# Banded attention: softmax sums by TensorE from a slot mask, reciprocal taken from PSUM

## The chip, the cores and the metric

The kernel runs on all 8 cores of one Trainium2 chip, as one program. The metric is device time in microseconds (us) of the slowest core; smaller is better. The engines are TensorE (PE in the profile; PEld is its weight load), VectorE (DVE), ScalarE (ACT), GpSimd (POOL) and SyncE (SP).

## The reference

A chain of twelve steps on x (2 sequences of 1024 tokens, width 128): feed-forward and expert steps around four attentions. The change lies in one of them, the attention within a band of 128 positions, with a slope for each of 16 heads of width 8:

```python
scores = jnp.einsum('bhqd,bhkd->bhqk', q, k) / math.sqrt(HEAD_DIM)
...
scores = scores + pos_diff[None, None, :, :] * slopes[None, :, None, None]
...
mask = (col > row) | (col <= row - WINDOW)
...
scores = jnp.where(mask[None, None, :, :], neg, scores)
probs = jax.nn.softmax(scores, axis=-1)
out = jnp.einsum('bhqk,bhkd->bhqd', probs, v)
out = out.transpose(0, 2, 1, 3).reshape(B, S, D_MODEL)
return out @ wo.T + bo
```

## The kernel before

Each core works through one sequence of 1024 tokens; the stages follow each other, each a block of five instruction queues. The stage at hand is done in full by every core.

`window_attention` (L1722) loads weights, masks and slopes while it normalises, `window_inputs` (L1744) makes queries, keys and values, and `window_chunks` (L1821) does the attention. It is this last function that changes. It goes through 8 chunks of 128 queries (`PER_B`), each with four rows (`ROWS`) of four heads (`SLOTS`). A chunk sees two blocks of 128 keys, its own and the one before; the first chunk sees one. The heads of a row are the slots h = 0 to 3, each with 32 of TensorE's rows or columns.

A row s goes through these steps:

- TensorE, `scores` (L1911): four matmuls into banks 0 to 3. They wait until VectorE has read the row before from these banks.
- VectorE, `bias_and_max` (L1978): four custom operations that add the slopes, write `biased` to SBUF and keep the maximum (`low`), each with a small read of the accumulator.
- ScalarE, `exponentials` (L2032): four exponentials from `biased` to `expd` with `accum_out`, which gives the sum over the keys in `sums`, each followed by a read of the accumulator.
- TensorE, `turn` (through `nc_t`, L355): eight transposes of `expd` into banks 4 and 5. They wait for the exponentials and for both copies of the row before.
- VectorE and ScalarE, `copy_turned` (L1988, L2040): bank 4 by the one, bank 5 by the other, into `probsT`.
- TensorE, `times_v` (L1939): eight products, 32 columns wide, of `vals` (values masked to one slot, made by GpSimd, L1890) with `probsT`. They add up over the four rows and two blocks in bank 6 or 7, columns 0 to 127, with features on the partitions and queries along the bank.

Once in a chunk the sums become factors. VectorE takes the reciprocal of the 16 sums of a query (L1995) and spreads it to 128 columns (L1998). TensorE turns that into columns 128 to 255 of bank 6 or 7 (in `finish`), ScalarE copies it to SBUF (L2046), and VectorE multiplies the products by it into `yT` (L2005).

The order on each queue is written out by hand in the `tile` functions. With s the row at hand, TensorE's queue holds scores of row s + 2, turn of s, value products of s - 1; VectorE's holds bias and maximum of s + 2, copy of s; ScalarE's holds the exponentials of s + 1, copy of s. The steps of a chunk's end are put into the first two rows of the next one: TensorE's `finish` behind the first turn, ScalarE's `copy_inverse` behind the first copy, VectorE's `finish` behind the copy of row 1. `later` gives the row some steps ahead, across chunks. Semaphores with `ahead` start at that count, which SyncE adds as the stage is set up.

`slot_cols` [P, SLOTS, P], from the host, is 1 where a column's head has that place among the rows of its slot, else 0. GpSimd uses it as the mask for `vals`.

## Time and profile before

| | us |
|---|---|
| three runs: median (lowest to highest) | 1374.51 (1372.36 to 1375.93) |
| the profiled execution | 1377.05 |
| its span on the slowest core (3) | 1375.3 |
| spans of the other cores | 1356.6 to 1372.4 |
| mean granted TensorE clock, die 0 and die 1 | 0.930, 0.933 |
| busy: TensorE, weight loads, VectorE, ScalarE, GpSimd | 1186.0, 963.3, 925.7, 699.7, 438.2 |

The span is the time from the first to the last instruction of one core. Busy shares are means over stages with different limits, so the stage of the change is read by itself, from its own stretches, waits and timeline. A matmul's end in the records is modelled; distances between starts are the firmer numbers. In a row of the timeline, what stands in brackets is how long the engine was idle before it and what ended that; "issue" is a gap for which the profile shows no wait. An f32 matmul that is no transpose has two records, with a weight load each.

### The profile page before, as it was taken

The numbers are of one execution on the slowest core, as the hardware profiler recorded it, in microseconds if no ns is written. First come the engines' busy times: TensorE is split into PE (matmuls) and PEld (weight loads), VectorE is DVE, ScalarE is ACT, GpSimd is POOL, SyncE is SP. The second block draws the span as 40 slices with busy tenths as digits, with TensorE's granted clock in tenths as the row PEclk, the third lists the DMA queues.
The fourth block names the chain that finished last, engine by engine and source line by source line (L and its number), as shares of the span: only waits on it lengthen the run. The fifth ranks groups of instructions, "written<-read, shape, count | busy, mean of one in ns | idle before, by whom it ended". The sixth has DMA issues, their size and how long they took to land. (4 is left out here: it accounts for less than half of the span.)

```text
span 1375.3 us, 21019 instructions; the slowest of 8 cores (1356.6 to 1375.3 us)
## 1 busy us (share of the span) xinstructions
PE 1186.0 (86%) x7513; PEld 963.3 (70%) x7513; DVE 925.7 (67%) x1845; ACT 699.7 (51%) x1362; POOL 438.2 (32%) x408
## 2 busy tenths in 40 slices
PE   7798899987888999898399999689889969999776
PEld 6466688854566887676277777667667658888775
DVE  3454788778867887688455455568787955555478
ACT  3204566568985665664232322266578743433354
POOL 0111244213213541264343343127366620000053
PEclk9789999997999999999599999889999989999968
DMA  1103510020036000341100000033213020000030
GB/s 44 47 2 86 174 66 0 1 92 2 2 99 183 27 1 1 92 124 34 69 1 2 1 1 1 2 92 123 74 51 124 1 98 1 1 2 1 1 125 5
DMA packets 35480, 63.76 MB, mean 46 GB/s; under 512 B 6792, under 2 KB 17288, under 8 KB 35120
## 3 DMA queue, kind: packets, MB, share of 16 engines
q1 hardware_dynamic: 35376, 62.42, 14.3%
q8 instruction: 60, 0.98, 0.3%
q14 instruction: 44, 0.36, 0.1%
HBM read 62.11 MB, written 0.29 MB: 45 GB/s over the span
## 5 line engine op out<-in xcount | busy, mean ns | idle before, releaser
L1439 PE MATMUL banks<-moe_a_xn_high,moe_a_w_up_high 128*128 128x512 f32 x256 | 103.5, 404 | 9.5 <-DVE moe_a_combT L627 4.3
L1441 PE MATMUL banks<-moe_a_xn_high,moe_a_w_up_low 128*128 128x512 f32 x256 | 102.9, 402 | 0.0
L1440 PE MATMUL banks<-moe_a_xn_low,moe_a_w_up_high 128*128 128x512 f32 x256 | 102.7, 401 | 0.0
L1053 ACT ACTIVATE moe_a_silu<-banks 128x512 f32<-128x512 f32 x96 | 57.4, 598 | 75.0 <-PE banks L1441 74.7
L1053 ACT ACTIVATE moe_b_silu<-banks 128x512 f32<-128x512 f32 x96 | 57.4, 598 | 73.5 <-PE banks L1441 73.0
L1073 DVE TENSOR_TENSOR moe_a_full<-moe_a_silu,banks 128x512 f32<-128x512 f32 x96 | 65.7, 685 | 41.0 <-ACT moe_a_silu L1053 37.6
L1073 DVE TENSOR_TENSOR moe_b_full<-moe_b_silu,banks 128x512 f32<-128x512 f32 x96 | 65.7, 685 | 39.0 <-ACT moe_b_silu L1053 36.0
L1077 DVE TENSOR_TENSOR moe_a_hidden_low<-moe_a_full,moe_a_hidden_high 128x512 fp32r<-128x512 f32 x96 | 86.1, 897 | 0.2 <-ACT moe_a_hidden_high L1060 0.2
L1077 DVE TENSOR_TENSOR moe_b_hidden_low<-moe_b_full,moe_b_hidden_high 128x512 fp32r<-128x512 f32 x96 | 85.2, 888 | 0.2 <-ACT moe_b_hidden_high L1060 0.2
L1439 PE MATMUL banks<-moe_b_xn_high,moe_b_w_up_high 128*128 128x512 f32 x192 | 78.2, 407 | 7.8 <-DVE moe_b_combT L627 4.4
L1439 PE MATMUL banks<-moe_a_hidden_high,moe_a_w_down_high 128*128 128x512 f32 x160 | 66.4, 415 | 18.3 <-DVE moe_a_hidden_low L824 8.4
L105 PE MATMUL banks<-ident 128*128 128x128 f32 x388 | 66.1, 320 | 16.4 <-PEq L75 10.0
L1440 PE MATMUL banks<-moe_b_xn_low,moe_b_w_up_high 128*128 128x512 f32 x192 | 77.2, 402 | 0.0
L1441 PE MATMUL banks<-moe_b_xn_high,moe_b_w_up_low 128*128 128x512 f32 x192 | 77.0, 401 | 0.0
L105 PEld LDWEIGHTS banks<-ident 128*128 128x128 f32 x388 | 59.2, 230 | 18.9 <-issue 13.3
L1439 PEld LDWEIGHTS banks<-moe_a_xn_high,moe_a_w_up_high 128*128 128x128 f32 x256 | 50.0, 195 | 21.6 <-POOL moe_a_w_up_low L1135 4.8
L2032 ACT ACTIVATE window_chunks_expd<-window_chunks_biased,window_chunks_low 128x256 f32<-128x256 f32 (+1 forms) x128 | 63.1, 528 | 0.3 <-DVE window_chunks_low L1978 0.2
L1441 PE MATMUL banks<-moe_a_hidden_high,moe_a_w_down_low 128*128 128x512 f32 x160 | 63.2, 395 | 0.0
L1440 PE MATMUL banks<-moe_a_hidden_low,moe_a_w_down_high 128*128 128x512 f32 x160 | 63.2, 395 | 0.0
L1060 ACT CAST moe_b_hidden_high<-moe_b_full 128x512 fp32r<-128x512 f32 x96 | 58.8, 613 | 7.8 <-DVE moe_b_full L1073 7.8
L1060 ACT CAST moe_a_hidden_high<-moe_a_full 128x512 fp32r<-128x512 f32 x96 | 58.8, 613 | 6.8 <-DVE moe_a_full L1073 6.7
L1439 PE MATMUL banks<-moe_b_hidden_high,moe_b_w_down_high 128*128 128x512 f32 (+1 forms) x128 | 50.0, 391 | 9.8 <-DVE moe_b_hidden_low L1077 4.2
(533 smaller groups left out, 3344.3 us busy)
## 6 DMA issues: line engine op xcount, KB each, us to landing
moe_a_weight<-weights_by_expert SPq DMA_DIRECT2D x24, 512.0 KB, 9.9
moe_b_weight<-weights_by_expert SPq DMA_DIRECT2D x16, 512.0 KB, 9.3
moe_a_raw_up<-in_moe_up SPq DMA_DIRECT2D x2, 1024.0 KB, 11.8
moe_a_raw_down<-in_moe_down SPq DMA_DIRECT2D x2, 1024.0 KB, 13.6
window_slope<-in_win_slope SPq DMA_DIRECT2D x1, 2048.0 KB, 9.5
moe_b_raw_up<-in_moe_up SPq DMA_DIRECT2D x2, 1024.0 KB, 10.8
moe_b_raw_down<-in_moe_down SPq DMA_DIRECT2D x2, 1024.0 KB, 12.8
moe_a_raw_up<-in_moe_up SPq DMA_DIRECT2D x3, 512.0 KB, 8.4
```

The source lines that it names most:

```text
L105: pe.matmul(chip.psum[:, 7, 3 * P:4 * P], chip.ident[:, :], chip.ident[:, :], start=True, stop=True)
L1053: act.activation(silu[:, k % 2, :], up_slot(k, 0), ACT.Silu).then_inc(silu_done, 1)
L1060: act.copy(hidden[0][:, (k - 1) % HB, :], full[:, (k - 1) % 2, :]).then_inc(high_done, 1)
L1073: dve.tensor_tensor(full[:, k % 2, :], silu[:, k % 2, :], up_slot(k, 1), ALU.mult).then_inc(full_done, 1)
L1077: dve.tensor_tensor(hidden[1][:, k % HB, :], full[:, k % 2, :], hidden[0][:, k % HB, :].bitcast(F32), ALU.subtract).then_inc(low_done, 1)
L1439: pe.matmul(out, w_high, x_high, start=first, stop=False)
L1440: pe.matmul(out, w_high, x_low, start=False, stop=False)
L1441: return pe.matmul(out, w_low, x_high, start=False, stop=last)
L2032: act.activation(expd[r % 2][:, h, blocks_of(first), :], biased[r % 2][:, h, blocks_of(first), :], ACT.Exp, bias=low[:, r % 2, h:h + 1], s ...
```

## The change

The sums are no longer made by ScalarE. `times_v` issues for each value product a second product with the same moving data and `slot_cols[:, r, rows]` as weights, into columns 128 to 255 of the same bank, so that the sum of each head stands there once for each of its 8 features, already with features on the partitions. VectorE takes the reciprocal of these 128x128 sums straight from PSUM into one buffer `inverseT`, then multiplies. Gone are `accum_out`, the 128x16 reciprocal and its spread, the turn of the inverse, its copy by ScalarE, and the semaphores `spread_done`, `inverse_turned` and `inverse_copied`. `place` is renamed `turned_place`.

```diff
@@ -1828,10 +1828,7 @@
         expd = [st.sb(f"expd{p}", [P, SLOTS, 2, P]) for p in range(2)]
         probsT = [st.sb(f"probsT{p}", [P, 2, SLOTS, P]) for p in range(2)]
         low = st.sb("low", [P, 2, SLOTS])
-        sums = st.sb("sums", [P, 2, H])
-        inverse = st.sb("inverse", [P, H])
-        spread_inv = [st.sb(f"spread_inv{p}", [P, H, DH0]) for p in range(2)]
-        inverseT = st.sb("inverseT", [P, 2, P])
+        inverseT = st.sb("inverseT", [P, P])
         prepared_v = st.sem("prepared_v")
         scores_done = st.sem("scores_done", ahead=2 * ROWS)
         biased_done = st.sem("biased_done", ahead=2)
@@ -1840,8 +1837,7 @@
         own_ready = st.sem("own_ready", ahead=1)
         other_ready = st.sem("other_ready", ahead=1)
         used = st.sem("used", ahead=2 * ROWS)
-        inverse_done, spread_done = st.sem("inverse_done"), st.sem("spread_done", ahead=1)
-        inverse_turned, inverse_copied = st.sem("inverse_turned", ahead=2), st.sem("inverse_copied")
+        inverse_done = st.sem("inverse_done")
         y_done = st.sem("y_done", ahead=2)
         block = st.block()
         psum = chip.psum
@@ -1871,7 +1867,7 @@

             return psum[:, 0:SLOTS, P if first else 0:2 * P]

-        def place(first, a, h):
+        def turned_place(first, a, h):
             return (h // 2, h % 2) if first else (a, h)

         def half_of(buf, first, half):
@@ -1919,7 +1915,7 @@
                 pe.wait_ge(other_ready, s + 1)
                 for a in range(1 if first else 2):
                     for h in range(SLOTS):
-                        bank, col = place(first, a, h)
+                        bank, col = turned_place(first, a, h)
                         mm = nc_t(pe, psum[:, 4 + bank, col * P:(col + 1) * P], expd[r % 2][:, h, 1 - a, :], chip)
                 mm.then_inc(turned, 1)

@@ -1934,18 +1930,15 @@
                 blocks = 1 if first else 2
                 for a in range(blocks):
                     for h in range(SLOTS):
-                        half, col = place(first, a, h)
+                        half, col = turned_place(first, a, h)
                         rows = slice(32 * h, 32 * h + 32)
-                        mm = pe.matmul(psum[rows, 6 + p, 0:P], vals[p][:, a, r, rows], probsT[r % 2][:, half, col, :],
-                                       start=(r == 0 and a == 0), stop=(r == ROWS - 1 and a == blocks - 1), skip_group_check=True)
+                        for place, columns in ((slice(0, P), vals[p][:, a, r, rows]), (slice(P, 2 * P), slot_cols[:, r, rows])):
+                            mm = pe.matmul(psum[rows, 6 + p, place], columns, probsT[r % 2][:, half, col, :],
+                                           start=(r == 0 and a == 0 and place.start == 0), stop=(r == ROWS - 1 and a == blocks - 1), skip_group_check=True)
                 mm.then_inc(used, 1)

             def finish(b, c, p, first):
-                n = b * PER_B + c
                 times_v(b, c, p, ROWS - 1, first)
-                pe.wait_ge(spread_done, n + 2)
-                nc_t(pe, psum[:, 6 + p, P:2 * P], spread_inv[p][:, :, :].rearrange("p h e -> p (h e)"),
-                     chip).then_inc(inverse_turned, 1)

             def tile(b, c, p, first, second, last):
                 if first:
@@ -1987,22 +1980,14 @@
                 dve.wait_ge(used, s + 7)
                 dve.tensor_copy(half_of(probsT[r % 2], first, 0), half_of_bank(first, 0)).then_inc(own_ready, 1)

-            def invert(b, c, p):
-
-                n = b * PER_B + c
-                dve.wait_ge(exp_done, (n + 1) * ROWS * SLOTS + 2 * SLOTS)
-                dve.wait_ge(spread_done, n + 1)
-                dve.reciprocal(inverse[:, :], sums[:, p, :]).then_inc(inverse_done, 1)
-                dve.wait_ge(inverse_done, n + 1)
-                dve.wait_ge(inverse_turned, n + 1)
-                dve.tensor_copy(spread_inv[p][:, :, :], inverse[:, :].unsqueeze(2).to_broadcast([P, H, DH0])).then_inc(
-                    spread_done, 1)
-
             def finish(b, c, p):
                 n = b * PER_B + c
                 dve.wait_ge(used, (n + 3) * ROWS)
-                dve.wait_ge(inverse_copied, n + 1)
-                dve.tensor_tensor(chip.yT[:, bass.ts(n, P)], psum[:, 6 + p, 0:P], inverseT[:, p, :],
+                if n > 0:
+                    dve.wait_ge(y_done, n + 2)
+                dve.reciprocal(inverseT[:, :], psum[:, 6 + p, P:2 * P]).then_inc(inverse_done, 1)
+                dve.wait_ge(inverse_done, n + 1)
+                dve.tensor_tensor(chip.yT[:, bass.ts(n, P)], psum[:, 6 + p, 0:P], inverseT[:, :],
                                   ALU.mult).then_inc(y_done, 1)

             def tile(b, c, p, first, second, last):
@@ -2016,7 +2001,6 @@
                     copy_turned(b, c, p, r, first)
                     if r == 1 and not first:
                         finish(b, c - 1, 1 - p)
-                invert(b, c, p)
                 if last:
                     finish(b, c, p)

@@ -2030,20 +2014,13 @@
                 act.wait_ge(turned, s + 1)
                 for h in range(SLOTS):
                     act.activation(expd[r % 2][:, h, blocks_of(first), :], biased[r % 2][:, h, blocks_of(first), :], ACT.Exp,
-                                   bias=low[:, r % 2, h:h + 1], scale=-1.0,
-                                   accum_out=sums[:, p, h * ROWS + r:h * ROWS + r + 1]).then_inc(exp_done, 1)
+                                   bias=low[:, r % 2, h:h + 1], scale=-1.0).then_inc(exp_done, 1)

             def copy_turned(b, c, p, r, first):
                 s = (b * PER_B + c) * ROWS + r
                 act.wait_ge(turned, s + 3)
                 act.wait_ge(used, s + 7)
                 act.copy(half_of(probsT[r % 2], first, 1), half_of_bank(first, 1)).then_inc(other_ready, 1)
-
-            def copy_inverse(b, c, p):
-                n = b * PER_B + c
-                act.wait_ge(inverse_turned, n + 3)
-                act.wait_ge(y_done, n + 1)
-                act.copy(inverseT[:, p, :], psum[:, 6 + p, P:2 * P]).then_inc(inverse_copied, 1)

             def tile(b, c, p, first, second, last):
                 if first:
@@ -2053,10 +2030,6 @@
                     if ahead:
                         exponentials(*ahead)
                     copy_turned(b, c, p, r, first)
-                    if r == 0 and not first:
-                        copy_inverse(b, c - 1, 1 - p)
-                if last:
-                    copy_inverse(b, c, p)

             tile_loop(act, tile)
```

## Rows read from the trace of the kernel before

**Rows 1.** Busy us (count) of PE, PEld, DVE, ACT, POOL; then PEclk, DMA.

```profile
316.00:326.00 10.00, 9.53 (x65) 6.02 (x66) 7.94 (x47) 9.83 (x47) 3.66 (x3) 0.50 0.01 2
326.00:336.00 10.00, 8.60 (x105) 5.80 (x104) 8.62 (x38) 9.21 (x35) 2.51 (x2) 0.89 0.01 2
346.00:356.00 10.00, 8.14 (x116) 5.88 (x114) 9.04 (x42) 10.00 (x38) 2.52 (x2) 1.00 0.01 2
```

**Rows 2.** Waits from 316 to 392 us: total us, times, longest.

```profile
PEld banks L355 <- ACT window_chunks_expd L2032: 14.0, 20, 1.2
```

**Rows 3.** Timeline of one row at full clock: start us, us, engine, line, operation.

```profile
349.93 0.60 ACT L2040 COPY window_chunks_probsT<-banks 128x512 f32<-128x512 f32 x1
...
350.39 0.55 ACT L2032 ACTIVATE window_chunks_expd<-window_chunks_biased,window_chunks_low 128x256 f32<-128x256 f32 x1
...
350.64 0.86 PEld L355 LDWEIGHTS banks<-ident,window_chunks_expd 128*128 128x128 f32 x8 [0.82 <-ACT window_chunks_expd L2032]
...
350.80 0.23 ACT L2032 ACTIVATION_READ_ACCUMULATOR window_chunks_expd<-window_chunks_biased,window_chunks_low 128x1 f32 x1
...
350.89 0.53 ACT L2032 ACTIVATE window_chunks_expd<-window_chunks_biased,window_chunks_low 128x256 f32<-128x256 f32 x1
...
351.66 0.38 PEld L1939 LDWEIGHTS banks<-window_chunks_probsT,window_chunks_vals 128*32 128x32 f32 x16 [0.17 <-issue]
...
352.24 0.19 PEld L1911 LDWEIGHTS banks<-window_k_split,window_q_split 32*128 32x128 f32 x4 [0.20 <-issue]
...
352.68 0.42 DVE L1978 CUSTOM_DVE_ANT_0 window_chunks_biased<-banks,window_slope 128x256 f32<-128x256 f32 x1 [0.21 <-PE banks L1911]
```

**Rows 4.** The same timeline, VectorE: bias, copy, multiply, and the next chunk's start.

```profile
345.29 0.42 DVE L1978 CUSTOM_DVE_ANT_0 window_chunks_biased<-banks,window_slope 128x256 f32<-128x256 f32 x1
...
346.32 0.42 DVE L1978 CUSTOM_DVE_ANT_0 window_chunks_biased<-banks,window_slope 128x256 f32<-128x256 f32 x1
...
346.71 0.69 DVE L1988 COPY window_chunks_probsT<-banks 128x512 f32<-128x512 f32 x1
...
349.26 0.68 DVE L1988 COPY window_chunks_probsT<-banks 128x512 f32<-128x512 f32 x1
...
349.87 0.28 DVE L2005 TENSOR_TENSOR y_features<-banks,window_chunks_inverseT 128x128 f32<-128x128 f32 x1
...
350.20 0.42 DVE L1978 CUSTOM_DVE_ANT_0 window_chunks_biased<-banks,window_slope 128x256 f32<-128x256 f32 x1
...
355.25 0.42 DVE L1978 CUSTOM_DVE_ANT_0 window_chunks_biased<-banks,window_slope 128x256 f32<-128x256 f32 x1
```

**Rows 5.** The same timeline, TensorE's weight loads around the turn of the inverse.

```profile
347.18 0.14 PEld L355 LDWEIGHTS banks<-ident,window_chunks_spread_inv 128*128 128x128 f32 x1 [0.20 <-issue]
...
347.44 0.19 PEld L1911 LDWEIGHTS banks<-window_k_split,window_q_split 32*128 32x128 f32 x4
```

**Rows 6.** Groups of VectorE's instructions by form: busy us, mean ns.

```profile
L2995 DVE RECIPROCAL features_inverse<-features_inverse 128x16 f32<-128x16 f32 x8 | 2.0, 253 | 0.3
...
L1995 DVE RECIPROCAL window_chunks_inverse<-window_chunks_sums 128x16 f32<-128x16 f32 x8 | 1.9, 243 | 0.0
...
L323 DVE RECIPROCAL norm_rstd<-norm_std 128x8 f32<-128x8 f32 x4 | 0.8, 203 | 4.8 <-ACT norm_std L337 4.8
```

**Rows 7.** L1939 in 0.03 us (PE, PEld busy, count); retention's L1609 in the timeline.

```profile
351.66:351.69 0.03, 0.03 (x4) 0.03 (x4) 1.00 0.00 0
...
84.14 0.80 PEld L1609 LDWEIGHTS banks<-retention_chunks_probs,retention_chunks_vals 128*32 128x32 f32 x16 [0.36 <-DVE retention_chunks_probs L1643]
```

**Rows 8.** Timeline of TensorE's weight loads at half clock, first chunk.

```profile
321.64 0.20 PEld L1939 LDWEIGHTS banks<-window_chunks_probsT,window_chunks_vals 128*32 128x32 f32 x8 [0.33 <-issue]
...
322.24 0.29 PEld L1911 LDWEIGHTS banks<-window_k_split,window_q_split 32*128 32x128 f32 x4 [0.39 <-DVE window_chunks_low L1978]
```

**Rows 9.** Timeline of the stage's end.

```profile
394.78 0.65 PE L1939 MATMUL banks<-window_chunks_probsT,window_chunks_vals 128*32 128x128 f32 x16 [0.21 <-DVE window_chunks_probsT L1988]
...
396.09 0.29 DVE L2005 TENSOR_TENSOR y_features<-banks,window_chunks_inverseT 128x128 f32<-128x128 f32 x1 [0.94 <-ACT window_chunks_inverseT L2046]
```

## Prediction

> **What bounds the kernel now.** I looked first at the spans of the eight cores, which lie within 1.4% of each other, so that one core stands for all; the rows are of the slowest, core 3. The change touches one stage, the banded attention from 313 to 396 us, so I read the busy time of each engine in stretches of it. In the first stretch TensorE is at half clock (1.2 GHz) and nearly always busy; in the next the clock rises (mean 0.89, so up to about 328 us at half); from there on ScalarE is busy all the time, VectorE 90% and TensorE 81% [rows 1]. The list of waits says the same from the other side: the turns of the exponentials wait 14.0 us, in 20 places, for ScalarE's exponentials [rows 2]. ScalarE is the bound in all chunks at full clock.
>
> The timeline gives the steps. A chunk of four rows takes 355.25 - 345.29 = 9.96 us [rows 4]. On ScalarE an exponential is followed 0.41 us after its start by its accumulator read and 0.09 us later by the next exponential; the copy of a turned half leads by 0.46 us to the next exponential [rows 3]. A row is 4 x 0.49 + 0.46 = 2.43 us (0.50 in the rows shown, 0.49 over the row), and four rows with the small copy of the inverse make the 9.9 us.
>
> TensorE, from one weight load to the next kind's: turn to value products 351.66 - 350.64 = 1.02, value products to scores 352.24 - 351.66 = 0.58 [rows 3], scores to turn 0.40 when nothing else is late (0.19 us of loads, and the 0.20 us gap that each change of shape shows) [rows 3]. That is 2.00 us a row. VectorE: bias and maximum, 346.71 - 345.29 = 1.42; copy 349.87 - 349.26 = 0.61; last multiply 350.20 - 349.87 = 0.33 [rows 4]; the 128x16 reciprocal 0.24 a chunk [rows 6], and the spread behind it. There is a third limit, a circle through both, since each queue is in fixed order: a turn, the value products behind it (1.02 later), the scores behind those (+0.58), VectorE's sight of the scores (352.68 - 352.24 = 0.44), bias and maximum (1.42), VectorE's copy until TensorE may turn again (0.69 and about 0.1; ScalarE's 0.60 copy at 349.93 lets the turn load at 350.64) [rows 3, 4]. It spans two rows: (1.02 + 0.58 + 0.44 + 1.42 + 0.79) / 2 = 2.13 us a row. ScalarE's 2.43 is the longest, which is why only it shows.
>
> **What goes.** 128 accumulator reads: 0.09 us each of ScalarE's pitch, as an exponential could start where the read starts (0.41 after the last); 4 x 0.09 = 0.37 us a row. ScalarE's row falls to 2.06, a chunk to 8.3 us. The small copy of the inverse goes with it. TensorE loses one turn a chunk, 347.44 - 347.18 = 0.26 us [rows 5]. VectorE loses the 128x16 reciprocal and the spread. Two semaphores fewer are counted up at the stage's start by SyncE; they are not those that TensorE first waits for, so nothing.
>
> **What comes, TensorE.** Each value product gets a second product with the same moving data and the slot mask as weights: 8 more a row (4 in the first chunk), 240 in all. Eight f32 products are 16 loads and 16 matmuls in the records. Four of each start within 0.03 us [rows 7], and 16 loads take 0.38 us [rows 3]; in the retention stage, where the products alternate between two 32-column groups instead of four, 16 loads take 0.80 us [rows 7]. So the column groups work side by side, and a round of four costs (0.80 - 0.38) / 4 = 0.107 us. Sixteen more records in four groups are four rounds: +0.44 us a row, at half clock +0.21 us a round. The unknown is whether four groups stay side by side: the new order is product and sum of one group, then of the next, so four records in a row, not two, go to one group. Below, +0 is excluded, as all four groups are full already; above, two groups side by side give 12 more rounds (1.3 us a row). I take four: today a record already starts ahead of an earlier one, since the two records of the first product go to one group and yet four groups start together [rows 7].
>
> **What comes, VectorE.** A 128x128 reciprocal from PSUM in each chunk. The trace has none. Reciprocals of 8 and 16 elements take 203 and 243 or 253 ns: 5.0 to 6.2 ns an element [rows 6], so 0.80 to 0.94 us; at the pace of the 512-element copy (0.69 us, 1.05 ns an element and fixed cost in it) it would be 0.36. I take 0.87, as the rows of the same operation are nearer than a copy, and keep 0.36 and 1.0. With 0.05 us of wait on its own result and the 0.33 of the multiply, VectorE has 1.26 us in one piece between the copy of row 1 and the next bias. Behind it stand that bias (the next chunk's first row), the exponentials of ScalarE and the next scores of TensorE. Its waits are no matter: the value products of the chunk before ended a row earlier, and the earlier multiply is its own.
>
> **The sum.** TensorE's row: 0.40 + 1.02 + 1.02 = 2.44 us, a chunk 9.76. The circle: (1.02 + 1.02 + 0.44 + 1.42 + 0.79) / 2 = 2.35. VectorE's chunk: 4 x 2.03 + 1.26 = 9.38. ScalarE's: 8.3. So TensorE takes the place of ScalarE at 2.44, and VectorE has 0.41 us to spare a row. Its 1.26 us piece delays the next bias by 0.85; the circle gives back 2 x 0.09 of it, the rest, 0.66 us, is paid by all. A chunk: 9.76 + 0.66 = 10.42 against 9.96, +0.46. About 60 us, six chunks, run at full clock: +2.8 us. Before that the four rows of the first chunk gain two rounds of 0.21 each (four products in place of eight; the row is TensorE's there, the value products giving way to scores after 322.24 - 321.64 = 0.60 us, the 0.39 ahead of the scores being put down to VectorE but hardly longer than the 0.33 that the change of shape costs here [rows 8]), 1.7 us, less the 0.26 of the turn [rows 5]: +1.4. At the end 396.09 - 394.78 = 1.31 us from the last value products to the last multiply [rows 9] become 0.65 + 0.44 + 0.05 + 0.87 + 0.05 = 2.06, +0.75, while the last two rows' eight exponentials, where ScalarE still leads, give -0.7: zero. Together +4.2 us. The profiled execution took 1377.05 us (its span 1375.3), 2.5 above the median 1374.51; it would become 1381.3, and the median 1378.7. Range of this case: 1375.5 to 1382, from the reciprocal (0.80 to 1.0 us: -0.4 to +0.8) and 0.1 us either way in the change of shape, 24 rows (2.4 us).
>
> **The rivals.** (1) The reciprocal runs at a copy's pace, 0.36 us: the piece is 0.75 us and delays by 0.16 after what there is to spare; a chunk is 9.9 us, the stage +0.6 with the first chunk's part: 1375. For it: nothing but the absence of a wide reciprocal in the trace. (2) Faster, the other side: the sums cost TensorE's queue nothing. The place is the gap in which TensorE now waits for ScalarE, 0.82 us ahead of the turn at 350.64, 0.2 of it change of shape [rows 3]. This needs rounds that are not full, so that the sums fit between the products; then the circle stays 2.13, VectorE leads with 4 x 2.03 + 1.26 = 9.4 us a chunk, six chunks give -3.4, and with a short reciprocal -6: 1368 to 1371. It decides once the sums add less than about 0.15 us to TensorE's row. Against it: 0.38 to 0.80 us for four and two groups, an exact doubling. (3) Late starts: each group's four records hold up the next group by one round, 11 rounds for 8: +0.32 us a row more, TensorE's row 2.76, a chunk 11.1, six of them +7, the first chunk about +3.5: +10.6, 1385. (4) Two groups at once: the value products take 0.15 + 16 x 0.107 = 1.86 us, the row 3.3, the chunk 13.3, and the stage gains 3.3 x 6 and 6 or 7 in the first rows: +26, 1400. For it: no row here has four records in a row for one group. (5) Strict order of starts: 25 rounds for the 32 records, since only the last of a group's four runs beside the first of the next; 4.2 to 4.3 us a row, +56 us, 1430. Against it: the four starts in 0.03 us [rows 7].
>
> The Trainium skill, "TensorE: Matmul & The Clock Gate", Part 3, says that packed matmuls start and end strictly in program order; that is rival 5, and the trace disagrees: by that rule today's 16 records would start over 8 rounds, 0.86 us, and they are loaded in 0.38 [rows 3]. The same page speaks of a queue 64 deep from which weight loads are pulled ahead, which bears on rivals 3 and 4 (32 records with their loads fill 64 places) and is shown by no row here beyond 16.
>
> **Chances.** Forecast case 0.44; (1) 0.12; (2) 0.08; (3) 0.14; (4) 0.17; (5) 0.05. A measurement of this kernel tells about 0.3% (4.1 us) from no change. The forecast case lies at that line, half of it above: slower 0.14 + 0.17 + 0.05 + 0.22 = 0.58, and a little from the unknown of a loop that no trace has shown yet, 0.59; same 0.12 + 0.22 - 0.01, 0.32; faster 0.09. The forecast is +4.2 us, 1378.7. The range leaves out (5) and most of (2), and reaches to (4): 1371 to 1401; the forecast case alone is 1375.5 to 1382.
>
> **What would show it.** Right: ScalarE idle some 20% of the stage, waiting for VectorE's maximum; no accumulator reads; 32 loads in some 0.8 us for a row's value products; a reciprocal of 0.8 to 0.95 us; turns no longer released by ScalarE; a chunk of 10.3 to 10.6 us. Wrong: 32 loads in over 1.1 us (rivals 3 to 5), a reciprocal under 0.5 us (rival 1), a chunk under 9.9 us (rival 2), or a stage that differs by the clock: at half clock a two-block row gains 0.86 us and not 0.44, so an earlier or later rise of the clock moves the sum by about 0.4 us a row.

## The result and the profile after

The changed kernel took 1381.54 us in the median of six runs, the kernel before 1374.7 beside it: a ratio of 1.0043, interval 1.0028 to 1.0058, so slower by some 0.4%, about 5.9 us. Two of the six executions of the changed kernel, at 1408.78 and 1485.47 us, had a lower clock granted to some of the cores; such executions are left out of every ratio, and where they were many, with times up to 8% apart for one and the same kernel, the kernels below are read by chunk and stage, which did not scatter. The forecast was 1378.7 us and slower. Timed once more, on another chip, the ratio was 1.0048 (1.0018 to 1.0078).

The page of the profiled execution (1381.86 us), its first lines:

```profile
span 1379.8 us, 21792 instructions; the slowest of 8 cores (1365.2 to 1379.8 us)
## 1 busy us (share of the span) xinstructions
PE 1197.8 (87%) x7985; PEld 976.8 (71%) x7985; DVE 927.3 (67%) x1837; ACT 689.8 (50%) x1226; POOL 437.6 (32%) x408
```

TensorE has 11.8 us more than before, ScalarE 9.9 less. The stage by stretches, on core 1 (columns as in [rows 1]):

```profile
316.00:326.00 10.00, 8.39 (x68) 5.61 (x68) 6.50 (x43) 8.00 (x24) 5.28 (x4) 0.50 0.01 2
326.00:336.00 10.00, 9.41 (x159) 7.04 (x161) 9.80 (x45) 8.85 (x21) 2.52 (x2) 1.00 0.01 2
346.00:356.00 10.00, 9.46 (x176) 7.44 (x170) 9.03 (x39) 8.73 (x20) 2.53 (x2) 1.00 0.01 2
```

In the last row ScalarE, busy all the time in [rows 1], is down to 8.73 and TensorE up from 8.14 to 9.46; VectorE has not moved. The waits from 316 to 396 us, which answer to [rows 2]:

```profile
DVE window_chunks_biased L1971 <- PE banks L1907: 7.7, 16, 0.8
...
PEld banks L1907 <- DVE window_chunks_low L1971: 6.5, 11, 1.3
...
ACT window_chunks_expd L2016 <- DVE window_chunks_low L1971: 4.4, 9, 0.7
...
PEld banks L355 <- ACT window_chunks_expd L2016: 3.8, 10, 0.4
```

TensorE's long wait for the exponentials, 14.0 us in 20 places, is 3.8 in 10. VectorE now waits for TensorE's scores, and TensorE and ScalarE for VectorE. The timeline shows where. Two rows with the chunk's end between them, answering to [rows 3] and [rows 4] (start, us, engine, line):

```profile
349.29 0.19 PEld L1907 LDWEIGHTS banks<-window_k_split,window_q_split 32*128 32x128 f32 x4 [0.20 <-issue]
...
349.61 0.86 PEld L355 LDWEIGHTS banks<-ident,window_chunks_expd 128*128 128x128 f32 x8
...
350.63 0.18 PEld L1936 LDWEIGHTS banks<-window_chunks_probsT,window_chunks_vals 128*32 128x32 f32 x8 [0.17 <-issue]
350.63 0.45 PE L1936 MATMUL banks<-window_chunks_probsT,window_chunks_vals 128*32 128x128 f32 x8
...
350.77 0.26 PEld L1936 LDWEIGHTS banks<-window_chunks_probsT,window_slot_cols 128*32 128x32 f32 x8
...
350.88 0.42 PE L1936 MATMUL banks<-window_chunks_probsT,window_slot_cols 128*32 128x128 f32 x8
...
350.99 0.28 PEld L1936 LDWEIGHTS banks<-window_chunks_probsT,window_chunks_vals 128*32 128x32 f32 x8
...
351.21 0.28 PEld L1936 LDWEIGHTS banks<-window_chunks_probsT,window_slot_cols 128*32 128x32 f32 x8
...
351.23 1.71 ACT L2016 ACTIVATE window_chunks_expd<-window_chunks_biased,window_chunks_low 128x256 f32<-128x256 f32 x4
...
351.68 0.19 PEld L1907 LDWEIGHTS banks<-window_k_split,window_q_split 32*128 32x128 f32 x4 [0.20 <-issue]
...
351.72 0.95 DVE L1988 RECIPROCAL window_chunks_inverseT<-banks 128x128 f32<-128x128 f32 x1
...
352.70 0.29 DVE L1990 TENSOR_TENSOR y_features<-banks,window_chunks_inverseT 128x128 f32<-128x128 f32 x1
...
352.91 0.41 DVE L1971 CUSTOM_DVE_ANT_0 window_chunks_biased<-banks,window_slope 128x256 f32<-128x256 f32 x1
...
354.40 1.71 ACT L2016 ACTIVATE window_chunks_expd<-window_chunks_biased,window_chunks_low 128x256 f32<-128x256 f32 x4 [0.68 <-DVE window_chunks_low L1971]
...
354.42 0.19 PEld L1907 LDWEIGHTS banks<-window_k_split,window_q_split 32*128 32x128 f32 x4 [0.54 <-DVE window_chunks_low L1971]
...
355.04 0.86 PEld L355 LDWEIGHTS banks<-ident,window_chunks_expd 128*128 128x128 f32 x8 [0.43 <-ACT window_chunks_expd L2016]
...
357.11 0.19 PEld L1907 LDWEIGHTS banks<-window_k_split,window_q_split 32*128 32x128 f32 x4 [0.20 <-issue]
...
359.49 0.19 PEld L1907 LDWEIGHTS banks<-window_k_split,window_q_split 32*128 32x128 f32 x4 [0.20 <-issue]
```

The first row is TensorE's alone: 351.68 - 349.29 = 2.39 us, with no wait for another engine. Its parts are scores to turn 0.32, turn to value products 1.02, value products and sums to the next scores 1.05. Then VectorE has its piece, from 351.72 to 352.91, and the next two rows take 2.74 and 2.69 us; the fourth is 2.38 again. The chunk is 359.49 - 349.29 = 10.20 us, against 9.96. ScalarE's exponentials have a pitch of 0.40 us, four in 1.71, and no reads.

Two measures serve from here on. The chunk is the distance between the scores of a row and those of the same row a chunk later, at full clock; from one chunk to the next it differs by 0.02 us at most in nearly all cases. The stage's length goes from the first load of the scores to the end of the last multiply, as the mean of the eight cores, since the clock rises in it at another moment on each core. It is 82.7 us before (cores 82.1 to 83.1) and 84.3 after (83.7 to 85.3).

### The profile page after: what moved, and what is told of

Its sections match the earlier page's. It is cut to its first block and busy times, and to the rows that moved or that the text cites. A ratio compares the mean times of both kernels' runs of the same rounds, so it can differ in the third digit from the quotient of the medians.

```text
span 1379.8 us, 21792 instructions; the slowest of 8 cores (1365.2 to 1379.8 us)
## 1 busy us (share of the span) xinstructions
PE 1197.8 (87%) x7985; PEld 976.8 (71%) x7985; DVE 927.3 (67%) x1837; ACT 689.8 (50%) x1226; POOL 437.6 (32%) x408
## 5 line engine op out<-in xcount | busy, mean ns | idle before, releaser
L1077 DVE TENSOR_TENSOR moe_b_hidden_low<-moe_b_full,moe_b_hidden_high 128x512 fp32r<-128x512 f32 x96 | 85.3, 889 | 0.2 <-ACT moe_b_hidden_high L1060 0.2
L1439 PE MATMUL banks<-moe_b_hidden_high,moe_b_w_down_high 128*128 128x512 f32 (+1 forms) x128 | 50.1, 391 | 11.1 <-DVE moe_b_hidden_low L1077 5.4
L1441 PEld LDWEIGHTS banks<-moe_a_xn_high,moe_a_w_up_low 128*128 128x128 f32 x256 | 50.1, 196 | 11.1
## 6 DMA issues: line engine op xcount, KB each, us to landing
moe_b_raw_up<-in_moe_up SPq DMA_DIRECT2D x2, 1024.0 KB, 11.2
```

The lines of the kernel that those rows point to most:

```text
L1077: dve.tensor_tensor(hidden[1][:, k % HB, :], full[:, k % 2, :], hidden[0][:, k % HB, :].bitcast(F32), ALU.subtract).then_inc(low_done, 1)
L1439: pe.matmul(out, w_high, x_high, start=first, stop=False)
L1441: return pe.matmul(out, w_low, x_high, start=False, stop=last)
```

## The experiments

**The kernel before, without accumulator reads.**

```diff
-                                   bias=low[:, r % 2, h:h + 1], scale=-1.0,
-                                   accum_out=sums[:, p, h * ROWS + r:h * ROWS + r + 1]).then_inc(exp_done, 1)
+                                   bias=low[:, r % 2, h:h + 1], scale=-1.0).then_inc(exp_done, 1)
```

> The kernel before with the exponentials' accum_out removed and nothing else; the sums are set to one, so the softmax stays undivided (this part is left out). Theory A (after the reads are gone the two-row circle of TensorE and VectorE is next, 2.1 to 2.2 us a row): a chunk of 8.7 to 8.9 us instead of 9.96, stage 76 to 77 us instead of 82.7, total about 1368. Rival (the reads were hidden, VectorE or TensorE held the row anyway): chunk over 9.7 us, total within 2 us of before.

The sums are set to one ahead of the loop, by a line that the diff leaves out, so this kernel leaves out the division. The stage took 74.5 us, a chunk 8.62 (scores at 345.31 and 353.93):

```profile
345.31 0.19 PEld L1911 LDWEIGHTS banks<-window_k_split,window_q_split 32*128 32x128 f32 x4
...
351.81 1.72 ACT L2033 ACTIVATE window_chunks_expd<-window_chunks_biased,window_chunks_low 128x256 f32<-128x256 f32 x4
...
353.93 0.19 PEld L1911 LDWEIGHTS banks<-window_k_split,window_q_split 32*128 32x128 f32 x4
```

So the reads did bound the kernel, and taking them alone is worth 8.2 us of the stage. The four rows take 2.15 us in the mean, where the circle of the prediction has 2.13: with ScalarE faster, the circle shows. Stage and chunk came out below both expected ranges (76 to 77 and 8.7 to 8.9 us). The ratio, 1.0045 (0.9982 to 1.0107), says nothing either way; the cores with a granted clock of 0.926 or more do: their mean span was 1357.0 us, that of such cores of the kernel before beside it 1365.0.

**The kernel before, with the sums made beside the products, unused.**

```diff
-                        mm = pe.matmul(psum[rows, 6 + p, 0:P], vals[p][:, a, r, rows], probsT[r % 2][:, half, col, :],
-                                       start=(r == 0 and a == 0), ...
+                        for part, columns in ((slice(0, P), vals[p][:, a, r, rows]), (slice(2 * P, 3 * P), slot_cols[:, r, rows])):
+                            mm = pe.matmul(psum[rows, 6 + p, part], columns, probsT[r % 2][:, half, col, :],
+                                           start=(r == 0 and a == 0 and part.start == 0), ...
```

> The kernel before with the second products added (slot mask as weights, into columns of the bank that nobody reads); everything else, the accumulator reads too, as before. Theory A (TensorE's row of 2.36 us lies just under ScalarE's 2.43): chunk 10.0 to 10.2 us, first chunk +1.4 us, stage 84.5 to 86 us, total +2 to +3 us, 1377. Rival B (most of the loss of the change is the reciprocal, the sums are hidden in the gap ahead of the turn): chunk 9.96, stage +1.4 from the first rows alone. Rival C (denser TensorE work costs time elsewhere in the program, outside this stage): stages outside longer by 3 us or more than those of a kernel without the sums.

The sums go to columns 256 to 383 of the bank, which nobody reads. The stage took 84.6 us, a chunk 10.15. Rows of 2.19, 2.61, 2.45 and 2.71 us became 2.39, 2.61, 2.45 and 2.71: TensorE's 2.39 shows in the one row in which ScalarE was quicker than that, and ScalarE hides the sums in the other three. The ratio, 1.001 (0.9947 to 1.0074), says nothing of the total; what this kernel costs outside the stage, its rival C, is taken up further down. The 32 loads are those of the changed kernel:

```profile
349.98 0.18 PEld L1940 LDWEIGHTS banks<-window_chunks_probsT,window_chunks_vals 128*32 128x32 f32 x8 [0.17 <-issue]
350.11 0.26 PEld L1940 LDWEIGHTS banks<-window_chunks_probsT,window_slot_cols 128*32 128x32 f32 x8
...
351.02 0.19 PEld L1911 LDWEIGHTS banks<-window_k_split,window_q_split 32*128 32x128 f32 x4 [0.20 <-issue]
```

**The changed kernel, four groups' products first, then four groups' sums.**

```diff
                 for a in range(blocks):
-                    for h in range(SLOTS):
-                        ...
-                        for place, columns in ...
+                    for part in range(2):
+                        for h in range(SLOTS):
+                            ...
+                            columns = slot_cols[:, r, rows] if part else vals[p][:, a, r, rows]
```

> The changed kernel with the products of a block issued first for all four groups and then the four sums, so that at most two records in a row go to one group. Theory A (four groups stay side by side in either order): the 32 loads of a row's value products take the same 0.85 us and the total is that of the changed kernel, 1380.5, within 1 us. Rival (the four records in a row to one group cost a round or more): loads shorter by 0.1 us or more a row, total 3 us or more lower.

The stage took 83.5 us, a chunk 10.13, a row of TensorE's 2.35. Four records in a row for one group cost 0.04 us a row: the groups do run beside each other in the order of the change too, with a trifle of the hold that rival 3 puts at 0.32. The two rows behind VectorE's piece do not shorten in sum (2.77 and 2.65 us, where they were 2.74 and 2.69), so a chunk gains only 0.07 us. The ratio, 1.0062 (0.9998 to 1.0125), is that of the unchanged order within its interval.

**The changed kernel again.**

> The changed kernel once more, for a second trace of all eight cores and a narrower ratio. Its first trace shows this stage only 1.5 us longer than before in the mean of the cores, but the total 5.6 us longer. Theory A (the stage's 1.5 us is all that the change does, the rest is where the clock's steps fall in the other stages): the other stages together scatter by 3 us or more between the two traces of the same kernel, and the ratio comes out nearer 1.001 to 1.003. Rival C (the change costs some 4 us outside the stage): the other stages repeat their sum within 1 us and the ratio stays at 1.004.

The stage took 84.2 us. The medians, 1412.22 us and 1393.2 for the kernel before beside it, and a trace whose mean core took 1385.8 us do not decide between its two theories.

**A copy in the reciprocal's place.**

```diff
-                dve.reciprocal(inverseT[:, :], psum[:, 6 + p, P:2 * P]).then_inc(inverse_done, 1)
+                dve.tensor_copy(inverseT[:, :], psum[:, 6 + p, P:2 * P]).then_inc(inverse_done, 1)
```

> The changed kernel with VectorE's 128x128 reciprocal replaced by a copy from PSUM of the same size (the division is left out). Read from the stage's length at full clock, mean of the cores: 84.2 us with the reciprocal. Theory A (VectorE's one piece stands in a queue on which TensorE waits, and all that goes beyond its spare time is paid in every chunk): the piece shrinks by 0.65 us, a chunk falls from 10.2 to TensorE's 4 x 2.39 = 9.56 to 9.7 us, the stage to 79.5 to 80.5. Rival D (TensorE alone is the bound, the piece is hidden): stage over 83.

This kernel leaves out the division. The stage took 80.2 us, a chunk 9.57, which is four rows of 2.39. The groups of instructions by form give the copy at 282 ns:

```profile
L1988 DVE COPY window_chunks_inverseT<-banks 128x128 f32<-128x128 f32 x8 | 2.3, 282 | 1.3 <-PE banks L1936 1.3
```

With 0.28 in place of 0.95 us VectorE's piece vanishes behind TensorE's row; so the slow rows, 10.20 - 9.57 = 0.63 us a chunk, are the reciprocal's.

**Half of the sums left out,** those of the second block.

```diff
-                        for place, columns in (...):
+                        for place, columns in (...)[:2 - a]:
```

> The changed kernel with the sums of one of the two key blocks left out (the sums are incomplete), so that the value products of a row have 4 products less. Theory A: two rounds of 0.107 us less on TensorE, row 2.18; the two-row circle and VectorE's 9.5 us a chunk then lead: chunk 9.6 to 9.9 us, stage 81 to 82 (84.2 in the changed kernel). Rival D (TensorE alone): chunk 8.7, stage 78. Rival B (the reciprocal alone is the loss): stage over 83.5.

The stage took 81.0 us, a chunk 9.74. The value products with the sums took 350.07 - 349.26 = 0.81 us:

```profile
349.26 0.18 PEld L1936 LDWEIGHTS banks<-window_chunks_probsT,window_chunks_vals 128*32 128x32 f32 x8 [0.17 <-issue]
...
350.07 0.19 PEld L1907 LDWEIGHTS banks<-window_k_split,window_q_split 32*128 32x128 f32 x4 [0.20 <-issue]
```

That is 0.24 below the 1.05 of all sums and 0.23 above the 0.58 of none [rows 3]: a block's sums, two rounds, cost 0.12 us a round.

**The reciprocal in two halves, one row apart, and the multiply a row behind them.**

```diff
-                    if r == 1 and not first:
-                        finish(b, c - 1, 1 - p)
+                    if r in (1, 2) and not first:
+                        invert(b, c - 1, 1 - p, r - 1)
+                    if r == 3 and not first:
+                        multiply(b, c - 1, 1 - p)
```

> The changed kernel with VectorE's work at a chunk's end in three pieces: half of the reciprocal behind the copy of row 1, the other half behind that of row 2, the multiply behind that of row 3. VectorE does some 0.15 us more in all. Theory A (a piece costs only what it has over VectorE's spare time of 0.36 us a row): pieces of 0.5, 0.5 and 0.3 us are nearly hidden, chunk 9.6 to 9.9 us, stage 81 to 82. Rival E (it is VectorE's total of work that counts, not where it stands): stage as in the changed kernel or longer, 84 to 85.

`finish` is split into `invert`, for 64 columns, and `multiply`; their bodies are not shown. The stage took 80.7 us, a chunk 9.57, the same as with the copy and just under the range expected, though two halves at 0.55 us are longer together than the whole at 0.95. What costs is the piece in one place, not VectorE's work.

**Both edits together,** as they stand in the two diffs: four by four, and in pieces.

> Both edits together: the products of a block for all four groups ahead of the four sums (0.7 us less in the stage's trace than the changed kernel), and VectorE's end of a chunk in three pieces. Theory A: stage 80 to 81.5 us, which is 1 to 2.5 us under the kernel before (82.7), total 0 to 2 us under it. Rival E: stage 83.5.

The stage took 79.8 us, a chunk 9.41, four rows of 2.35. The ratio was 1.0001 (0.9955 to 1.0047).

**The kernel before again, the reciprocal made twice, and the last version again.** The second doubles the suspected cost:

```diff
+                dve.reciprocal(spare[:, :], psum[:, 6 + p, P:2 * P])
                 dve.reciprocal(inverseT[:, :], psum[:, 6 + p, P:2 * P]).then_inc(inverse_done, 1)
```

> The kernel before once more, unchanged, for a second trace of it. It says how far a stage's length moves between two executions of one kernel. Theory A (the stage's +1.5 us of the mean core is the change's own): the stage of the windows is again 82.7 us, within 0.5, while the stages outside it move by 2 us or more in sum, as the clock's steps fall elsewhere. Theory B (stage lengths scatter by as much as the change moved them): the stage comes out at 83.5 us or more.

> The kernel after, with the reciprocal of the whole 128x128 product made once more into a spare tile ahead of the real one. Theory A (VectorE's piece is paid nearly in full at each chunk's end, as TensorE's row has no slack beside it): 0.95 us more on each of 7 inner chunks and once more at the stage's end, so the stage is 84.2 + 8 x 0.95 = 91.8 us at most, 90 to 92. Theory B (the piece is two thirds covered by the row that runs beside it, as forecast): 84.2 + 7 x 0.63 + 0.95 = 89.6 us or less, 87.5 to 89.9. If the piece costs nothing: under 86 us.

> The version with four groups' products ahead of four groups' sums and the reciprocal in two halves spread over three rows, timed once more. Theory A (what the stage gains reaches the end): the stage is 79.8 us as before, 2.9 us under the kernel before's 82.7, and the time is 0 to 3 us under that of the kernel before, ratio 0.998 to 1.000. Theory B (the stage's gain is lost in the stages that follow, as a part of the change's loss came from them): the stage is the same, and the ratio 1.000 to 1.003.

The kernel before had a stage of 82.6 us and a chunk of 9.96, as in its first trace: the 1.6 us of the stage are the change's own. With two reciprocals the stage took 90.9 us, in theory A's range, and most chunks 11.02. The timeline:

```profile
346.74 0.95 DVE L1989 RECIPROCAL window_chunks_spare<-banks 128x128 f32<-128x128 f32 x1
...
347.61 0.89 DVE L1990 RECIPROCAL window_chunks_inverseT<-banks 128x128 f32<-128x128 f32 x1
...
348.54 0.29 DVE L1992 TENSOR_TENSOR y_features<-banks,window_chunks_inverseT 128x128 f32<-128x128 f32 x1
...
350.25 0.19 PEld L1908 LDWEIGHTS banks<-window_k_split,window_q_split 32*128 32x128 f32 x4 [1.35 <-DVE window_chunks_low L1972]
```

The second reciprocal starts 0.87 us after the first; TensorE's wait grows from 0.54 to 1.35, by 0.81, and the chunk by the same. What is added in this place is paid nearly in full, 0.82 of 0.87 us; what TensorE's row covers is used up by the first reciprocal.

The last version, timed again, had a stage of 79.6 us and a ratio of 0.9978 (0.994 to 1.0015). In its timeline TensorE goes from row to row without a wait:

```profile
346.00:356.00 10.00, 10.00 (x204) 7.83 (x192) 9.70 (x42) 9.49 (x23) 2.53 (x2) 1.00 0.02 3
```

It is quicker than the kernel before by 3 us in the stage, in both traces. That the whole is quicker is not shown: the interval reaches over one, and the cores with a granted clock of 0.926 or more took 1365.9 us in the mean, against 1366.2 for those of the kernel before beside it. Most of what the stage gains is lost outside it.

**The changed kernel a third time.**

> The changed kernel once more, unchanged, timed against the kernel before and with another trace. Its stage of the windows is 1.5 to 1.7 us longer than before's (84.3 against 82.7 and 82.6), its time was 5.9 us longer. Theory A (the time outside the stage moved by chance, as the clock's steps fell otherwise in other stages): the stage is 84.3 us again within 0.5, and the ratio comes out nearer to what the stage alone gives, 1.0005 to 1.0025. Theory B (the change costs time outside the stage too): the stage is the same, the ratio 1.003 to 1.006 again, and the mean core's span lies 4 us or more above before's 1365.8.

The stage took 84.4 us and the mean core's span 1371.8, 6.0 above that of the kernel before; the ratio was 1.0048. Theory B holds: the loss is real, and most of it lies outside the stage.

## Why the prediction was right or wrong

The sign and the likeliest case were right; the forecast of +4.2 us lies 1.7 below the 5.9 measured. But the sum is made of other parts than those that were forecast.

**The bound was read rightly.** ScalarE is idle 13% of the last stretch and not 20%, since its rows were forecast by pitch and the records count each instruction to its end; the mark that mattered is there for the most part: it releases the turns in 10 places, 3.8 us together, and at full clock once a chunk, in the row behind VectorE's piece (0.43 us). Three variants split the change, in the stage's length and in the chunk:

| | stage, us | chunk, us |
|---|---|---|
| before | 82.7 | 9.96 |
| without reads | 74.5 | 8.62 |
| changed, a copy for the reciprocal | 80.2 | 9.57 |
| changed | 84.3 | 10.20 |

Dropping the reads gives 8.2 us. The sums on TensorE take 5.7 of them (less the little that goes with the old inverse), and the reciprocal another 4.1. The remainder is +1.6. The shares hold in this order: with the reads left in, the same sums cost 84.6 - 82.7 = 1.9 us.

**TensorE's row: 2.44 forecast, 2.39 measured.** The four groups did run side by side: 1.05 us from value products to scores, where 1.02 was forecast and rivals 3, 4 and 5 wanted 1.3 to 2.8 us. The mis-sized term is scores to turn. I took 0.40, with 0.20 of gap for a change of shape; it is 0.32. In [rows 3] that stretch could not be seen bare, as the turn was waiting for ScalarE. A bare one was at hand at half clock, in the timeline of the kernel before, behind the scores at 322.24:

```profile
320.08 0.29 PEld L1911 LDWEIGHTS banks<-window_k_split,window_q_split 32*128 32x128 f32 x4 [0.38 <-issue]
...
322.75 0.71 PEld L355 LDWEIGHTS banks<-ident,window_chunks_expd 128*128 128x128 f32 x4 [0.22 <-issue]
```

It has 0.22 us of gap, where at the same clock the value products have 0.33 [rows 8] and the scores behind them 0.38, as at 320.08. The gap of this pair of shapes is the smallest of the three; at full clock it is 0.32 - 0.19 = 0.13 us, and I had carried over that of another pair. Four rows of 0.05 are the 0.2 us by which the chunk was forecast too long.

**VectorE's piece: right in its price, not quite in its parts.** The reciprocal took 0.95 us against 0.87, inside the bounds kept; the whole piece 352.91 - 351.72 = 1.19 against 1.26. I had the delay at 0.66 a chunk; the two late rows show 0.35 + 0.30 = 0.65 over 2.39. Rival 1, a reciprocal at a copy's pace, was wrong: a copy of that shape took 0.28 us. Rival 2 was wrong as well, though its mechanism came near in the unused sums beside the old kernel: there they cost 0.2 us of a chunk of 9.96, as three of four rows hid them. The change takes that cover away itself, together with the reads.

**The chunk: 10.42 forecast, 10.20 measured,** so six chunks give +1.5 and not +2.8.

**The first chunks: +1.4 forecast, some +0.1 measured** (1.6 of the stage less 1.5 of six chunks, the end giving nothing). The row at half clock did grow as forecast, by two rounds of 0.21:

```profile
322.14 0.29 PEld L1907 LDWEIGHTS banks<-window_k_split,window_q_split 32*128 32x128 f32 x4 [0.38 <-issue]
...
324.73 0.29 PEld L1907 LDWEIGHTS banks<-window_k_split,window_q_split 32*128 32x128 f32 x4 [0.38 <-issue]
```

That is 2.59 us, where it was 2.16 (from 320.08 to 322.24 in the trace of before; the line of the start stands above, that of the end in [rows 8]). But on this core the clock was at full from 326.0 us, 11.1 after the first load of scores; on the core that I had read it was 15.0 after it. The prediction named that as what would move its sum, by 0.4 us a row. The moment scatters from core to core, from 7.2 to 16.0 us, but it moves with the kernel as well. Counted from the first load of the scores, in the mean of the cores, the clock was at full after:

| | us | cores |
|---|---|---|
| before | 12.7 | 16, two traces |
| without reads | 14.8 | 8 |
| sums beside the products, unused | 10.2 | 8 |
| changed | 11.0 | 24, three traces |

On the cores where it came after 11.0 to 11.2 us the stage is 82.1 us before and 84.3 changed, 2.2 apart; on those near 14 us it is 83.0 and 85.4. So at an equal moment the change costs 2.2 to 2.4 us, of which the first chunks have 0.7 to 0.9, and the clock, which rises earlier beside it, gives most of that back. The prediction had named this but put it at nothing in its sum. Why the clock rises earlier no run here tells.

**The end: zero forecast, near zero.** The last products to the last multiply, which answers to [rows 9]:

```profile
396.66 0.23 PEld L1936 LDWEIGHTS banks<-window_chunks_probsT,window_chunks_vals 128*32 128x32 f32 x8
...
397.88 0.96 DVE L1988 RECIPROCAL window_chunks_inverseT<-banks 128x128 f32<-128x128 f32 x1 [1.27 <-PE banks L1936]
...
398.87 0.29 DVE L1990 TENSOR_TENSOR y_features<-banks,window_chunks_inverseT 128x128 f32<-128x128 f32 x1
```

398.87 - 396.66 = 2.21 us, 0.15 over the 2.06 forecast and 0.90 over the 1.31 of before. Yet from the scores of the last row to the end of the multiply it is 9.04 us against 9.13: the last rows' exponentials give it back, as forecast.

**What the sum left out.** It holds the stage alone: +4.2 forecast there, +1.6 measured, a miss of 2.6 us. The step that failed with the greater weight is the silent one, that nothing outside the stage changes. The mean core spends, in two traces of the kernels before and changed and one of the last version (a further trace of each of the latter two, with 1385.8 and 1387.5 us for the mean core, is left aside):

| us, mean of 8 cores | before | changed | last version |
|---|---|---|---|
| ahead of the stage | 308.9, 308.6 | 311.5, 309.8 | 307.2 |
| the stage | 82.7, 82.6 | 84.3, 84.4 | 79.6 |
| behind it | 974.1, 974.6 | 976.9, 977.7 | 976.7 |
| span | 1365.8, 1365.8 | 1372.7, 1371.8 | 1363.4 |

Behind the stage are some 3 us more, with a standard error of about 0.9 from the cores' scatter; ahead of it 2, within the scatter. There is no one place: the largest share (1.0 us) lies in the stretch that holds `gla_chunks`, whose length varies between about 242 and 245 us from core to core, and there in its opening, ahead of the loop: a standstill of all computing engines of 3.0 us in the mean before is 4.2 in the changed kernel.

The executions without a trace narrow it down. The first column has the mean span of the cores with a granted clock of 0.926 or more, less that of the kernel before beside it; the second is the first less the change in the stage's length. Standard errors are 0.7 to 1.1 us. (The chip on which the copy, half of the sums and the pieces were timed is left aside, since the kernel before has only 14 such cores there; the last version comes out there at +1.0 outside the stage, with an error of 1.2.)

| us over the kernel before | span | outside the stage |
|---|---|---|
| without reads | -8.0 | +0.2 |
| sums beside the products, unused | +3.7 | +1.8 |
| changed, again and a third time | +3.3, +4.0 | +1.7, +2.4 |
| changed, four by four | +3.1 | +2.3 |
| last version, again | -0.3 | +2.8 |

Every kernel with the second products pays some 2 us outside the stage, the one with the unused sums too, which has the buffers, semaphores and accumulator reads of the kernel before; for that one alone the 1.8 us are about two standard errors. The kernel without reads, which has no sums either, pays nothing that shows. So, as far as these errors allow, the loss goes with the products that were added, and not with the smaller set of buffers or with the stage's length. By what way they cost time in other stages stays open. The forecast came near the measured time in part by luck: these two misses, 2.6 down in the stage and 2 to 4 up outside it, nearly cancel.

**The order of starts.** In the Trainium skill, "TensorE: Matmul & The Clock Gate", Part 3, packed matmuls start strictly in program order. The trace of the changed kernel disagrees as that of before does: 32 loads with four records in a row for each column group go by in about 0.9 us, where strict order wants 25 rounds, 2.7 us. The starts show it outright: the program issues each group's sum behind its product, yet the eight records of the four groups' products start first, from 350.63 us on, and the first matmul of a sum at 350.88.

## What to carry to other kernels

Moving a small reduction from the engine that sets the pace to another one pays only with what that other has to spare in each row: here 8.2 us were gained, 5.7 went to TensorE as it became the bound, and 4.1 to a single long instruction of VectorE. Ask of the operation that takes a small one's place how long it is in one piece, and what waits in the queue behind it: the same reciprocal cut in two and spread over two rows cost nothing that shows. A sum over one stage leaves out what the rest of the program does: here that was more than the stage's own 1.6 us. And take the price of a gap from a place in the trace where it stands bare and between the same two shapes.

## What the runs showed of the hardware

- A VectorE reciprocal of 128x128 from PSUM takes 0.95 us, where a copy of the same shape takes 0.28; the half, 128x64, takes 0.55. From half to whole that is 6.3 ns an element, and some 0.15 us that do not depend on size. Two in a row start 0.87 us apart.
- TensorE matmuls in different column groups start out of the order of the program: eight of the products of four groups ahead of the first sum, though each group's sum is issued behind its product. f32 products 32 columns wide go at 0.11 to 0.12 us for a round of four groups, also with four records in a row for each group; alternating the groups after two records saves 0.04 us in a row of 32.
- A change of tile shape does not always cost the same: 0.13 us from scores (32x128) to turn (128x128) at full clock, where the other two changes show 0.17 and 0.20.
- TensorE's clock rose from half to full 12.7 us into the stage before the change and 11.0 after it, in the mean of 16 and 24 cores; with the kernel without reads it was 14.8, with the unused sums 10.2.
